# Reordering the expert loop of a mixture of experts: four mark buffers, adjacent up products, an expert's end in the next turn

**Profiler page.** How to read it: one execution, slowest core, us unless ns; L and a number is a source line. 1 busy time by engine, 2 the same in 40 slices (tenths; PEclk the granted TensorE clock), 3 DMA queues, 4 the chain that set the end, 5 groups by cost and what they waited for, 6 DMA issues and landing times. The chain is left out here.

```text
span 3051.7 us, 69997 instructions
## 1 busy us (share of the span) xinstructions
PE 2433.1 (80%) x24628; PEld 1761.2 (58%) x24628; DVE 1907.6 (63%) x4526; ACT 1547.1 (51%) x4232; POOL 1186.2 (39%) x1252
## 2 busy tenths in 40 slices
PE   3999689996789999996999689996734655973465
PEld 2777567774757777774777567774632333543233
DVE  6777447774455555556777457774566326996632
ACT  3888438885356666665888348884320013321000
POOL 2777127772023323323777027771001441110244
PEclk9999899998999999998999899997855667985567
DMA  2111101111011111111111101110120120001011
GB/s 78 34 34 34 43 11 34 33 34 54 0 30 37 33 33 37 33 33 54 34 33 34 39 15 33 34 33 8 41 68 12 21 23 28 2 2 55 12 22 22
DMA packets 77549, 95.48 MB, mean 31 GB/s; under 512 B 13360, under 2 KB 47280, under 8 KB 76464
## 3 DMA queue, kind: packets, MB, share of 16 engines
q1 hardware_dynamic: 65968, 82.91, 10.7%
q0 software_dynamic: 11264, 8.40, 2.0%
HBM read 27.57 MB, written 12.58 MB: 13 GB/s over the span
## 5 line engine op out<-in xcount | busy, mean ns | idle before, releaser
L635 POOL TENSOR_TENSOR t<-t 128x256 f32<-128x256 f32 x256 | 180.7, 728 | 414.2 <-DVE t L546 414.2
L649 POOL TENSOR_TENSOR t<-qn,comb 128x512 f32<-128x512 f32 x256 | 322.0, 1280 | 0.0
L950 POOL TENSOR_TENSOR qk<-t 128x512 f32<-128x512 f32 x128 | 161.7, 1284 | 402.7 <-issue 347.9
L503 ACT ACTIVATE prob<-psS,negmax 128x128 f32<-128x128 f32 x1024 | 279.4, 392 | 0.2
L1747 POOL DMA_INDIRECT xg<-yd,idx x64 | 62.5, 976 | 470.5 <-DVE idx L1884 455.9
L555 DVE COPY kRs<-psS 128x512 f32<-128x512 f32 x128 | 88.5, 692 | 211.1 <-PE psS L361 211.1
L546 DVE TENSOR_TENSOR t<-psF,comb 128x512 f32<-128x512 f32 x256 | 173.7, 679 | 19.6 <-PE psF L338 12.9
L635 POOL TENSOR_TENSOR qk<-t 128x256 f32<-128x256 f32 x256 | 183.3, 740 | 0.0
L510 ACT COPY probT<-psPO 128x512 f32<-128x512 f32 x256 | 148.9, 583 | 61.8 <-PE psPO L390 60.7
L563 DVE TENSOR_REDUCE ss<-sq 128x8 f32<-128x512 f32 x256 | 172.7, 674 | 9.5 <-ACT sq L463 9.5
L426 PEld LDWEIGHTS psPO<-WO,oT 128*128 128x128 f32 x1024 | 124.7, 192 | 85.6 <-ACT oT L497 85.6
(11 more groups left out here) (300 smaller groups left out, 6761.5 us busy)
## 6 DMA issues: line engine op xcount, KB each, us to landing
VA<-V SPq DMA_DIRECT2D x384, 130.0 KB, 2.4
comb<-in_rope_a SPq DMA_DIRECT2D x4, 1024.0 KB, 6.4
yd<-Z SPq DMA_DIRECT2D x2, 2048.0 KB, 9.0
WA<-in_wqkv SPq DMA_DIRECT2D x4, 768.0 KB, 4.3
E<-in_ew SPq DMA_DIRECT2D x2, 1024.0 KB, 7.2
acc<-X SPq DMA_DIRECT2D x1, 2048.0 KB, 15.9
out_x<-X SPq DMA_DIRECT2D x1, 2048.0 KB, 16.0
W<-in_w SPq DMA_DIRECT2D x4, 384.0 KB, 6.6
```

The source lines that it names most:

```text
L503: last = nc.scalar.activation(prob[:, q, s, :], psS[:, q, s * P:(s + 1) * P], ACT.Exp, bias=negmax[:, q, s:s + 1])
L635: return nc.gpsimd.tensor_tensor(out[:, a, :, 32 * h:32 * h + 32], x[:, a, :, 32 * h:32 * h + 32], y[:, a, :, 32 - 32 * h:64 - 32 * h], AL ...
L649: last = nc.gpsimd.tensor_tensor(out[:, 1], qn[:, 1], comb[:, u % TPB, x, 1].unsqueeze(1) .to_broadcast([P, HG, HD]), ALU.mult)
L950: last = nc.gpsimd.tensor_tensor(qk2[:, u % 2, :, :, 32 * h:32 * h + 32], t1[:, :, :, 32 * h:32 * h + 32], t2[:, :, :, 32 - 32 * h:64 - 32 ...
```

**Old kernel.**

| What | Value |
|---|---|
| Median of 3 runs | 3062.15 us (3062.07 to 3064.13) |
| Profiled execution, its own time | 3053.52 us |
| Span of its trace | 3051.7 us |
| TensorE busy with products | 2433.1 us, 80% of the span |
| VectorE, ScalarE, GpSimd busy | 1907.6 us, 1547.1 us, 1186.2 us |
| Granted TensorE clock, mean | 0.877 |
| Gathers (L1747): number, mean of one | 64, 976 ns |
| Marks (L1878): number, first and last start | 512, 2318.2 us and 3010.8 us |

**Computes.**

```python
n = b * t                                    # 4096 tokens
capacity = max(1, int(CAPACITY_FACTOR * n / e))   # 512 tokens for each of 8 experts
scores = (x_flat @ Wg.T).T
top_vals, token_idx = jax.lax.top_k(scores, capacity)
token_w = jax.nn.softmax(top_vals, axis=-1)
xg = x_flat[token_idx]
h = silu(einsum('eic,ehc->eih', xg, W1)) * einsum('eic,ehc->eih', xg, W3)   # 256 hidden
y = einsum('eih,ech->eic', h, W2) * token_w[..., None]
out = zeros_like(x_flat).at[token_idx.reshape(-1)].add(y.reshape(-1, c))
```

**Change tried.** In all three engines' loops the steps stand in another order. On TensorE the two halves of `up` follow each other, three quarters of `compact` come behind them and ahead of `down`, and the fourth behind `down`; `back` and `total` of an expert's list move into the next turn. ScalarE's `packed` moves to the start of the next turn, and so do VectorE's `out_rows`, `rows` and `weights`. The marks get four buffers, which take the place of `over`, the scratch output of the threshold search, now bfloat16. The five products that make `R` become one.

```diff
@@ -1455,7 +1455,7 @@
         NE = NT * EX
         SC = gb("SC", [P, NT, EX])
         S = gb("S", [P, BATCH * SEQ])
-        over = gb("over", [P, BATCH * SEQ])
+        over = gb("over", [P, BATCH * SEQ], BF16)
         gt = gb("gt", [P, 2, 4 * P])
         wide = gb("wide", [P, 2, 4, P])
         ext = gb("ext", [P, 2, EX])
@@ -1493,7 +1493,8 @@
         B4 = gb("B4", [P, NT, SG], BF16)
         value = gb("value", [P, NT, EX, 5], BF16)
         R = gb("R", [P, 2, NT, 5, SG], BF16)
-        hot = gb("hot", [P, 2, TPB, P], BF16)
+        hot = over[:].rearrange("p (c u k) -> p c u k", u=TPB, k=P)
+        RING = BATCH * SEQ // (TPB * P)
         GT = gb("GT", [P, P])
         G = gb("G", [P, EX, 5, SG])
         idx = gb("idx", [P, EX, SG], U32)
@@ -1777,7 +1778,7 @@
                             if u % 2 == 0:
                                 reach(pe, "hot", TPB * c + u + 2)
                             last = nc.tensor.matmul(psG[0:20, 0:P], R[:, e % 2, TPB * q + u].rearrange("p v b -> p (v b)"),
-                                                    hot[:, c % 2, u, :], start=(q == 0 and u == 0),
+                                                    hot[:, c % RING, u, :], start=(q == 0 and u == 0),
                                                     stop=(q == QUARTERS - 1 and u == TPB - 1))
                             last.then_inc(M["comp"], 1)
 
@@ -1815,23 +1816,23 @@
 
                     for e in range(-LEAD, EX):
                         n = e + LEAD
-                        if n < EX:
-                            compact(n, 0)
-                            compact(n, 1)
+                        if 1 <= n <= EX:
+                            back(n - 1)
                         if e >= 0:
                             turn(e)
                             up(e, 0)
-                        if n < EX:
-                            compact(n, 2)
-                        if e >= 0:
                             up(e, 1)
                         if n < EX:
-                            compact(n, 3)
-                            back(n)
+                            compact(n, 0)
+                        if 1 <= n <= EX:
+                            total(n - 1)
+                        if n < EX:
+                            compact(n, 1)
+                            compact(n, 2)
                         if e >= 0:
                             down(e)
                         if n < EX:
-                            total(n)
+                            compact(n, 3)
 
                 @block.scalar
                 def _(act):
@@ -1853,12 +1854,13 @@
                         nc.scalar.activation(sil[:, c, :], psS[:, c, :], ACT.Silu).then_inc(M["sil"], 1)
 
                     for e in range(-LEAD, EX):
+                        n = e + LEAD
+                        if 1 <= n <= EX:
+                            packed(n - 1)
                         if e >= 0:
                             turned(e)
                             gates(e, 0)
                             gates(e, 1)
-                        if e + LEAD < EX:
-                            packed(e + LEAD)
 
                 @block.vector
                 def _(dve):
@@ -1866,16 +1868,14 @@
                         reach(dve, "comp", NT * (e - 1))
                         link(dve, nc.vector.tensor_tensor(B4[:], bsl[:, :, e].unsqueeze(2).to_broadcast([P, NT, SG]),
                                                           iota4f[:].unsqueeze(1).to_broadcast([P, NT, SG]), ALU.is_equal))
-                        for v in range(5):
-                            last = nc.vector.tensor_tensor(R[:, e % 2, :, v, :], B4[:],
-                                                           value[:, :, e, v].unsqueeze(2).to_broadcast([P, NT, SG]), ALU.mult)
-                        link(dve, last)
+                        link(dve, nc.vector.tensor_tensor(R[:, e % 2], B4[:].unsqueeze(2).to_broadcast([P, NT, 5, SG]),
+                                                          value[:, :, e, :].unsqueeze(3).to_broadcast([P, NT, 5, SG]), ALU.mult))
 
                     def marks(e, q):
                         c = QUARTERS * e + q
-                        reach(dve, "comp", TPB * (c - 1))
+                        reach(dve, "comp", TPB * (c - RING + 1))
                         for u in range(TPB):
-                            nc.vector.tensor_scalar(hot[:, c % 2, u, :], iotab[:], pos[:, TPB * q + u, e:e + 1], None,
+                            nc.vector.tensor_scalar(hot[:, c % RING, u, :], iotab[:], pos[:, TPB * q + u, e:e + 1], None,
                                                     ALU.is_equal).then_inc(M["hot"], 1)
 
                     def rows(e):
@@ -1906,25 +1906,27 @@
                                                 wsl[:, e, :].unsqueeze(2).to_broadcast([P, SG, C]),
                                                 ALU.mult).then_inc(M["ysb"], 1)
 
-                    for e in range(-LEAD, EX):
+                    for e in range(-LEAD, EX + 1):
                         n = e + LEAD
                         if n < EX:
                             ranks(n)
+                        if e >= 1:
+                            out_rows(e - 1)
+                        if 1 <= n <= EX:
+                            rows(n - 1)
+                        if n < EX:
                             marks(n, 0)
                             marks(n, 1)
-                        if e >= 0:
+                        if 0 <= e < EX:
                             gated(e, 0)
                         if n < EX:
                             marks(n, 2)
-                        if e >= 0:
+                        if 0 <= e < EX:
                             gated(e, 1)
+                        if 1 <= n <= EX:
+                            weights(n - 1)
                         if n < EX:
                             marks(n, 3)
-                            rows(n)
-                        if e >= 0:
-                            out_rows(e)
-                        if n < EX:
-                            weights(n)
 
         def mixture(target, ahead=()):
```

**Outcome.** New time over old: 0.9531, so faster.

| | before | after |
|---|---|---|
| Median, 4 runs each | 3062.11 us (3054.47 to 3064.13) | 2916.94 us (2910.99 to 2921.30) |
| Ratio, 95% interval | | 0.9531 (0.951 to 0.9552) |
| Span of the trace | 3051.7 us | 2913.2 us |
| Granted TensorE clock, whole span | 0.877 | 0.903 |

The account below looks back on a forecast made before the run. TensorE's queue, waiting on VectorE's marks, was taken to bound the expert turns: 18.2 us at half clock, about 15.5 us expected, above GpSimd's 12.6 us floor. Saving 9.8 us times 12, 118 us, gave 2944 us, between 2908 and 2984 us.

Parts of the forecast that it names:

- TensorE's queue was the chain, and its waits for VectorE's marks could be filled: Expert blocks, turns of 25.3 us: the new order fills waits of 2.9 us and twice 1.7 us for VectorE's marks.
- Denser products would raise the clock: Ups and down products ran at 0.50, the last turns at 0.87; denser products should raise the clock, turns about 15.5 us.
- The half-clock sum: A turn's steps on TensorE at half clock, from packing to down: 18.2 us, saving 7.1 us in each of 12 turns.
- GpSimd's issue as a floor: Four gathers and four scatters, 0.3 us of issue each, bound a turn at 12.6 us; that would save 152 us.
- The sum went over the six full turns of each mixture only: The saving was counted in the 12 turns that both compute an expert and make a list: 118 us.
- The forecast's 9.8 us for each of 12 turns: Saving per turn in the expert blocks, from 25.3 us to about 15.5 us; 118 us in all.
- Counting the merged product and the bfloat16 scratch as nothing: The merged R product and the bfloat16 scratch were counted as no gain.
- The way in which the change would have been slower: Gathers asked one turn ahead: landings and queued scatters outlast a shortened turn, every turn waits, 3075 us; slower 0.03.

**Why the prediction was right, and which of its sizes were off.**

The prediction said 2944 us (2908 to 2984), faster; measured were 2916.94 us. Its direction and its range held, and so did its main cause: TensorE no longer stands behind marks that VectorE writes late, and its new order with four mark buffers brought 138 of the 145 us by itself. Two steps did not come out as forecast: that TensorE would stay near its half clock, and that GpSimd's issue would lie as a floor below the turns. The two misses pull in opposite directions, so that the time came within 27 us of the forecast is in part luck.

In what follows a full turn is one that runs an expert and makes a later expert's list; each of the two mixtures has six. The lead is the stretch ahead of them, the tail what GpSimd still issues behind the last product. Compactions are TensorE's products with the marks (`compact`), the back product is the transpose that ends a list (`back`), and ups and downs are the products of an expert's feed-forward.

**TensorE's queue was the chain, and its waits for VectorE's marks could be filled: right, and the main cause.** Before, a full turn of 25.3 us held 2.9 us of wait ahead of the first compaction and 1.7 us each ahead of the third and fourth. Putting TensorE's two ups next to each other and all compactions behind them, with four mark buffers and nothing else changed, took 138 us of the 145 (2923.2 us). The four buffers with the merged product but the old order made no difference beyond noise (3056.5 us, ratio 0.9978 to 1.0003). Whether the new order would do as much with the old two buffers was not run.

**Denser products would raise the clock: right, but sized too small.** The forecast summed a turn at half clock, 18.2 us, and lowered it by judgement to 15.5 us for a higher clock. Measured were 9.9 to 10.0 us, from back product to back product, for the three turns that nothing else held up (the second to the fourth), at a granted clock of 1.00, where the full turns before had 0.50 to 0.71. The half-clock sum did not describe what happened: at full clock both ups of a turn take 3.6 us, where at half clock each took 3.8, and the down products 2.05 instead of 3.78. The kernel before held the sign of it. The forecast read a clock of 0.87 for the last turns, which make no lists, from the stretch of 2480 to 2500 us, but that stretch still holds the turn before, with down products of 3.78 us; the last two turns by themselves ran at 0.98 and 1.00:

```profile
2485.00:2493.50 8.50, 6.42 (x30) 3.92 (x31) 2.37 (x5) 1.78 (x3) 6.98 (x6) 0.98 0.33 42
2493.50:2502.00 8.50, 6.34 (x30) 3.64 (x28) 2.10 (x4) 1.78 (x3) 5.41 (x4) 1.00 0.27 26
```

With the old order kept and filler products, which compute nothing that is used, in the three waits of a full turn, the kernel took 3008.4 us. The filler took no mark out of the way, and it raised the clock to 0.99 or more in four of the six full turns of the first mixture (0.85 and 0.79 in the others). A higher clock by itself is thus worth 53 us in that run, somewhat over a third of the gain; the remaining 92 us came only with the new order. The two do not add freely: in the six full turns of a mixture the products shrank by 41 us and the idle time by 32, but in the old order compactions keep the pace of the marks at either clock (with filler, sixteen took 2.66 us where the clock had fallen and 2.56 where it had not). Over the six turns TensorE was busy for 70% of the time before (100.6 of 144.4 us) at a clock of 0.61, and for 84% after (59.7 of 71.4 us) at 0.91. The Trainium skill says (Perfetto Trace Analysis, Matmul Optimizations) that the matmul engine scales its power with utilization, so that products should come back to back in batches. The trace agrees.

**GpSimd's issue as a floor: its size was right, its place was not.** The forecast put it at 12.6 us a turn and the turns above it, at 15.5. In the changed kernel GpSimd issues its sets of four gathers and four scatters one behind the other, with gaps of 0.3 us and no wait for data, from 2352.0 us to the end of the sixth set at 2428.7, 12.8 us a set:

```profile
2352.01 0.94 POOL L1748 DMA_INDIRECT xg<-yd,idx  x1 [7.70 <-DVE idx L1884]
...
2427.18 1.55 POOL L1758 DMA_INDIRECT acc<-ysb,idx  x1 [0.30 <-issue]
```

TensorE turned in 9.9 us at first, which is faster, and used up its lead over the gathers. From the fifth turn on it waited for gathered rows, and turns lasted 12.5 to 13.5 us. The waits in the first mixture, in total, number and longest:

```profile
PE psPO L1798 <- DMA xg<-yd,idx: 9.7, 4, 4.1
```

With two of four scatters left out, every turn from the second to the sixth took 9.9 us and the kernel 2858.5 us. That is below the forecast's range, so it is GpSimd's issue that kept the measured time inside it. GpSimd thus hides most of what the change does beyond TensorE's order. This rest, above all the move of an expert's end into the next turn, is worth 45 us when scatters are halved (2903.2 against 2858.5 us) and 6 us when they are not (2923.2 against 2916.9 us, a difference within the runs' scatter).

**The sum went over the six full turns of each mixture only: two terms were missing, and they nearly cancel.** The lead shrank by 8.4 us a mixture, because the first transposes no longer stand behind half of the third expert's compactions, which now run in the first full turn: from the back product of the second expert's list to them it was 6.7 us before and is 0.2 after, and the two back products of the lead are 7.7 us apart instead of 9.8. The last two turns and the tail grew by 9.5 us, because GpSimd had more scatters left to issue by then. Per mixture: 8.4 and 73.0 us gained, 9.5 given back, 71.9 in all. The forecast's 9.8 us for each of 12 turns was really 12.2 us: the six full turns of the first mixture went from 24.1 to 11.9 us on average, where the forecast had 25.3, read from one turn, and 15.5.

**Counting the merged product and the bfloat16 scratch as nothing: right for the total.** The threshold pass takes 4479 ns with either type. The merged product takes 0.82 us instead of 1.10; with the four buffers, in the old order, the two together made no difference beyond noise.

**The way in which the change would have been slower** (every turn waits for its rows) did appear, as the wait above, but at up to 4.1 us in four turns of a mixture, less than the waits removed.

**What to carry to other kernels.**

An engine that runs its steps in a fixed order should meet a step only when its inputs are old: look in the timeline for small steps that wait, and put the long independent work ahead of them, so that the producer catches up meanwhile. Then sum what each other engine must issue in a turn, because the next bound decides how much of a reordering is seen; here GpSimd's gathers and scatters, 12.8 us a turn, left 6 us to be seen of the 45 that the move of an expert's end and the smaller edits beside it are worth. Where the granted clock in a stretch is low, removed waits can pay twice, as they did here, and a sum with the products at full clock belongs in the forecast.

**What the runs showed of the hardware that was not expected.**

The clock fell to half with rather short waits: before, no product waited longer than 3.1 us for marks in the second mixture from 2860 us on, and the full turns there had a mean granted clock of 0.57 to 0.71. In the run with only TensorE's order and the four buffers changed, the clock dropped within the turn, from ups at full clock to down products of 3.67 us, after 3.5 us in which compactions came at the pace of marks. What exactly makes it drop was not tried.

The merged product seems to hold up GpSimd. Of the changed kernel's 128 gathers and scatters, four were longer by about 0.6 us, and each of them began within 0.15 us after the merged product for `R` had begun on VectorE; timeline of one, and below it GpSimd's gather before it:

```profile
2394.32 0.82 DVE L1871 TENSOR_TENSOR R<-B,value 128x640 bf16<-128x640 bf16 x1
2394.39 1.57 POOL L1748 DMA_INDIRECT xg<-yd,idx  x1 [0.30 <-issue]
```

```profile
2393.08 1.00 POOL L1748 DMA_INDIRECT xg<-yd,idx  x1 [0.30 <-issue]
```

A gather that follows one of 1.00 us took 1.57 us beside 0.82 us of VectorE. With five short products no gather was longer than 1.17 us and no scatter than 1.70, and in the two runs with filler products 17 gathers began within 0.03 us after the first of the five and took 0.94 to 0.98 us. The four cases of the merged product come to about 0.6 us each and 2.4 us in all; they are a coincidence in time, not tested by a run of its own. The Trainium skill (SBUF — State Buffer, SBUF: two separate sides) says that a VectorE operation with two SBUF inputs and a GpSimd one that reads SBUF share a port pair, which the one that starts first holds for its whole instruction. The trace agrees for the merged product in time; the five short ones, which have two SBUF inputs as well, held up no gather.
